# Streaming only the real columns in each tap of a sequential nine-tap convolution

## The chip, the cores and the metric

The program runs on the 8 cores of one Trainium2 chip, as one launch. Each core has its own engines: TensorE (PE) for matmuls, VectorE (DVE), ScalarE (ACT), GpSimd (POOL) and SyncE (SP), which issues most of the DMAs. The metric is the device time of the slowest core, in microseconds. A time that is given for a kernel is the median of its runs.

## The reference

Four layers follow each other on one image of 128 channels by 96 rows by 96 columns, in fp32, and each is `x = x + layer(group_norm(x))`: a neighbourhood attention, a message scan, a 3x3 convolution, and a deformable convolution. The change is in the second layer alone. With `xs` the 96 rows of the normalised image, each `[128 channels, 96 columns]`, it computes

```python
def f(s):
    y = conv1d(s, conv_w, padding=[(4, 4)])          # 128 -> 128 channels, 9 taps along the row
    return relu(y * scale + shift)
def step(carry, old_slice):
    new = f(carry) + old_slice
    return (new, new)
_, ys = scan(step, xs[0], xs[1:])                    # down the rows
new = concatenate([xs[:1], ys])
_, ys2 = scan(step, new[-1], new[:-1], reverse=True) # and up again
out = concatenate([ys2, new[-1:]])
```

Row k + 1 needs row k complete, so there are 95 steps down and 95 steps up, 190 in all, and none of them can begin before the one ahead of it has ended. The padding of 4 on both sides means that tap t of output column w reads input column w + t - 4, which is zero where it lies outside 0 to 95.

## The kernel before, in words

The first three layers are computed in full by every core; only the last one is split over the cores. The message scan is therefore the same 190 steps on each core, with nothing to share.

The image of this layer stands in a tile `pad`, viewed as `rows[channel, row, 104]`: 96 columns with 4 zero columns ahead and 4 behind. VectorE writes these zeros once, ahead of the scan. In the profile's rows `pad` is this view, `w1T` the weights of the nine taps (scaled ahead of time), `ps` the accumulators in PSUM and `ones` with `shiftd` a pair whose product is the shift.

One step is `message` in TensorE's program and `add_row` in VectorE's:

- TensorE first puts the shift into the bank (line 1325: two matmuls, one for output channels 0 to 63 and one for 64 to 127, `start=True` over all 96 columns). This needs no row, so it runs ahead of the wait.
- It then waits on `row_new`, and issues for each of nine taps and each of the two halves of output channels one matmul in fp32 (line 1333), 18 in all. Tap t streams `rows[:, src, t:t + 96]` and adds into all 96 columns of the bank. Both halves of a tap stream the same columns, each through its own 64 columns of the array.
- The last matmul counts up `row_ps`. VectorE waits for that, and one instruction (line 1651) takes the maximum of the bank and zero, adds the old row and writes the new row in place. That counts up `row_new`, and TensorE goes on.

The two sides use banks 0 and 1 in turn. The order is that of the written program; no planner is involved. On the way up VectorE also adds each finished row to the image `XG` (line 1666) and takes its statistics (line 1668), behind the instruction that the next step waits for. In the first 14 steps up, TensorE also transposes weights for later layers (line 1146), ahead of the wait on `row_new`.

Of the kernel before, what the change touches and what calls it, by code (L numbers as in the profile page):

```python
# [22 lines left out]
C, H, W = 128, 96, 96  # L23
# [119 lines left out]
def build_program(nc, d, consts, first, qmask, kmask, xq, kparts, qparts, values, out):  # L143

    with ExitStack() as ctx:
        def sb(name, shape, dt=F32):
            return ctx.enter_context(nc.sbuf_tensor(name, shape, dt))
# [10 lines left out]
        w1T = sb("w1T", [C, TAPS, C])  # L158
# [15 lines left out]
        ps = ctx.enter_context(nc.psum_tensor("ps", [C, 8, 512], F32))  # L174
# [10 lines left out]
        rows = pad[:].rearrange("p (h w) -> p h w", w=RP)  # L185
# [948 lines left out]
        def _(pe):  # L1134
            mm = nc.tensor.matmul
# [6 lines left out]
            def transpose_weights(n):  # L1142
                src, dst, m, width = JOBS[n]
                for w, col in src:
                    k = w.shape[0]
                    i = nc.tensor.transpose(ps[:, job_bank(n), col:col + k], w, ident[0:k, 0:k])
                i.then_inc(S["wt_ps"], 1)
# [173 lines left out]
            def message(k, bank, src, job=None):  # L1321

                halves = [slice(64 * e, 64 * e + 64) for e in range(2)]
                for o in halves:
                    mm(ps[o, bank, 0:W], shiftd[:, o], ones[:], start=True, stop=False)
                if job is not None:
                    if job - EARLY >= 4:
                        pe.wait_ge(S["wt_ev"], job - 2)
                    transpose_weights(job)
                pe.wait_ge(S["row_new"], k)  # L1330
                for t in range(9):
                    for o in halves:
                        m = mm(ps[o, bank, 0:W], w1T[:, t, o], rows[:, src, t:t + W], start=False, stop=(t == 8))  # L1333
                m.then_inc(S["row_ps"], 1)
            message(0, 0, slice(0, 1))
            for pair in range((H - 2) // 2):
                i = pair * 2 + 1
                message(i, 1, bass.ds(i, 1))
                message(i + 1, 0, bass.ds(i + 1, 1))
# [13 lines left out]
            for hh in range(2):  # L1353
                m = mm(ps[:, 5 + hh, :], sqT[:, 4, :], Fmap[:, 512 * hh:512 * hh + 512], start=True, stop=True)
# [27 lines left out]
            for n, (lo, k) in enumerate(ARM_ROWS):  # L1382
                pe.wait_ge(S["xg_ready"], n + 1)
                src = xg[:, W * lo:W * (lo + k)]
# [534 lines left out]
```

## Time and profile before

| | us |
|---|---|
| median of 3 runs | 1253.75 (1244.46 to 1254.86) |
| the profiled execution | 1255.27 |
| its span, slowest core (core 3) | 1253.4 |
| spans of its 8 cores | 1240.9 to 1253.4 |
| TensorE busy in the span | 1115.4 (89%) |
| VectorE busy in the span | 778.5 (62%) |
| the matmuls of the taps, line 1333, busy | 326.8 |

The page's time line has 40 slices of 31 us. The scan is in slices 13 to 25: TensorE is busy at nine tenths there, VectorE at one tenth on the way down and three on the way up, and the other engines and the DMAs do next to nothing. A matmul's own duration in a row is from its issue to the arrival of its last result, and neighbours overlap; what a stream of matmuls costs is the distance between their starts.

### The profile page before, as it was taken

What the parts mean: (1) busy time and instruction counts of PE and PEld (TensorE: products, weight loads), DVE (VectorE), ACT (ScalarE), POOL (GpSimd) and SP (SyncE); (2) the same over time, 40 slices, a digit from 0 to 9 for tenths busy, and PEclk for the clock granted to TensorE, in tenths of its full rate; (3) what the DMA queues carried; (4) which work ended last, traced back from release to release, by engine and by line L of the source; (5) the groups of instructions that cost most, each with busy time, mean ns of one, the idle gap of its engine ahead of it and who ended that gap; (6) DMA issues with size and microseconds to landing.
All of it is one profiled execution on the core that took longest, in us unless ns stands there. A gap on an engine that the chain in (4) does not pass through costs nothing.

```text
span 1253.4 us, 36400 instructions; the slowest of 8 cores (1240.9 to 1253.4 us)
## 1 busy us (share of the span) xinstructions
PE 1115.4 (89%) x15964; PEld 971.4 (77%) x15964; DVE 778.5 (62%) x1233; ACT 456.8 (36%) x923; POOL 468.1 (37%) x485
## 2 busy tenths in 40 slices
PE   0885999999979999999999997999669999999997
PEld 0653888888868888888888885555469999999996
DVE  7854788888761111112333335655579999999996
ACT  1444788888773000001100001000145555556542
POOL 2446685232114200001000001545256777777751
PEclk9897999999889999999999998999889999999998
DMA  9489677878723000000000000000000000000000
GB/s 244 104 168 209 128 147 152 169 147 154 136 72 127 3 3 2 3 3 3 2 3 3 3 2 2 1 1 1 0 1 1 1 2 1 7 1 2 8 1 7
DMA packets 60709, 63.27 MB, mean 50 GB/s; under 512 B 15527, under 2 KB 56337, under 8 KB 60039
## 3 DMA queue, kind: packets, MB, share of 16 engines
q1 hardware_dynamic: 53015, 56.57, 20.9%
q10 hardware_dynamic: 7040, 3.02, 1.2%
q8 instruction: 126, 2.06, 0.7%
q0 software_dynamic: 496, 1.35, 0.5%
q14 instruction: 32, 0.26, 0.1%
HBM read 50.24 MB, written 10.69 MB: 49 GB/s over the span
## 4 chain that ended last, share of the span: by engine, by line
PE 79%; DVE 8%; issue 5%; DMA 3%; SPq 1%; ACT 1%; DVEq 1%; POOL 1%; ACTq 0%; POOLq 0%
PE ps L1333 26%; PE ps L1452 15%; PE ps L1369 8%; PE ps L1437 6%; PE ps L1270 5%; PE ps L1257 5%; DVE pad L1651 4%; PE ps L1185 3%; PE ps L1245 3%; PE ps L1300 2%; DMA XG<-in_x 1%; PE ps L1295 1%; PE ps L1466 1%; PE ps L1402 1%; DMA work<-kparts 1%
## 5 line engine op out<-in xcount | busy, mean ns | idle before, releaser
L1333 PE MATMUL ps<-pad,w1T 128*64 128x96 f32 x6840 | 326.8, 249 | 34.0 <-DVE pad L1651 34.0
L1333 PEld LDWEIGHTS ps<-pad,w1T 128*64 128x64 f32 x6840 | 291.1, 137 | 68.8 <-DVE pad L1651 67.0
L1452 PE MATMUL ps<-Fwin,pad 128*128 128x176 f32 x1296 | 220.1, 316 | 9.0 <-issue 6.5
L1651 DVE SCALAR_TENSOR_TENSOR pad<-ps,pad 128x96 f32<-128x96 f32 x190 | 49.0, 258 | 284.0 <-PE ps L1333 284.0
L1452 PEld LDWEIGHTS ps<-Fwin,pad 128*128 128x128 f32 x1296 | 196.1, 192 | 11.1 <-issue 8.1
L813 POOL TENSOR_TENSOR pad<-pad 128x768 f32<-128x768 f32 x108 | 160.3, 1485 | 87.2 <-PE ps L1437 66.2
L1090 ACT ACTIVATE pad<-ps 128x384 f32<-128x384 f32 x216 | 94.4, 489 | 89.4 <-PE ps L1437 89.1
L729 POOL TENSOR_TENSOR work<-pad 128x392 f32<-128x392 f32 (+1 forms) x52 | 49.2, 976 | 195.4 <-DVE pad L1537 195.4
L845 ACT ACTIVATE tiny<-tiny 128x1 f32<-128x1 f32 x4 | 0.8, 203 | 300.9 <-DVE tiny L1528 300.9
L1602 DVE TENSOR_REDUCE pad<-ps 128x8 f32<-128x968 f32 x72 | 83.6, 1161 | 40.0 <-PE ps L1245 40.0
L1437 PE MATMUL ps<-cst,pad 128*128 128x128 f32 x693 | 98.0, 277 | 6.3 <-DVE pad L1835 4.4
L1437 PEld LDWEIGHTS ps<-cst,pad 128*128 128x128 f32 x693 | 84.8, 143 | 8.3 <-DVE pad L1835 4.7
L1607 DVE TENSOR_TENSOR work<-ps,pad 128x968 f32<-128x968 f32 x72 | 84.0, 1167 | 5.3
L682 POOL TENSOR_TENSOR XG<-pad,XG 128x128 f32<-128x128 f32 x72 | 32.8, 455 | 136.2 <-ACT pad L973 136.2
L983 ACT ACTIVATE pad<-ps 121x512 f32<-121x512 f32 x144 | 78.2, 596 | 13.7 <-PE ps L1257 7.3
L1270 PE MATMUL ps<-pad 121*64 121x17 f32 x2304 | 81.2, 212 | 0.3 <-ACT pad L983 0.2
L1270 PEld LDWEIGHTS ps<-pad 121*64 121x64 f32 x2304 | 74.1, 139 | 9.2 <-issue 0.9
L1257 PE MATMUL ps<-cst,work 128*121 128x128 f32 x576 | 79.7, 282 | 0.0
L966 ACT ACTIVATE work<-work 128x968 f32<-128x968 f32 x72 | 72.2, 1002 | 8.6 <-DVE work L1607 8.6
L1857 DVE TENSOR_TENSOR wcmT<-ps,wcmT 128x1056 f32<-128x1056 f32 x54 | 67.7, 1254 | 8.7 <-PE ps L1452 7.7
L1857 DVE TENSOR_TENSOR w2T<-ps,wcmT 128x1056 f32<-128x1056 f32 x54 | 67.9, 1258 | 4.3 <-PE ps L1452 1.5
L1257 PEld LDWEIGHTS ps<-cst,work 128*121 128x121 f32 x576 | 69.1, 185 | 0.9
(228 smaller groups left out, 1635.3 us busy)
## 6 DMA issues: line engine op xcount, KB each, us to landing
pad<-qparts SPq DMA_DIRECT2D x72, 192.0 KB, 5.2
pad<-values SPq DMA_DIRECT2D x132, 64.3 KB
XG<-in_x SPq DMA_DIRECT2D x4, 1152.0 KB, 12.0
qparts<-work SPq DMA_DIRECT2D x12, 384.0 KB, 6.3
XG<-in_x SPq DMA_DIRECT2D x12, 384.0 KB, 4.1
work<-in_L_conv_feat_s SPq DMA_DIRECT2D x1, 4096.0 KB
work<-kparts SPq DMA_DIRECT2D x36, 96.0 KB, 6.4
qparts<-work SPq DMA_DIRECT2D x12, 192.0 KB, 4.3
```

Source lines behind the costliest of these rows:

```text
L813: nc.gpsimd.tensor_tensor(PR[c % 2].rearrange("p (s a b) -> p s a b", a=WA, b=WB), HU[par][:, sl, :].unsqueeze(3).broadcast_to([C, CH, WA, ...
L1090: nc.scalar.activation(dst, src, ACT.Copy).then_inc(S["t_ev"], 1)
L1257: i = nc.tensor.transpose(ps[0:KEYS, 4 + j, 128 * q:128 * q + 128], Sx[n % 2][:, 4 * j + q], ident)
L1270: i = mm(ps[64 * e:64 * e + 64, 6 + n % 2, 256 + VW * h:256 + VW * h + VW], PT[0:KEYS, 128 * h + 64 * e:128 * h + 64 * e + 64], VT[n % VBU ...
L1333: m = mm(ps[o, bank, 0:W], w1T[:, t, o], rows[:, src, t:t + W], start=False, stop=(t == 8))
L1369: m = mm(ps[:, 4 * par + k, 0:384], wt, rows2[par][:, k, :, x:x + W], start=(x == 0), stop=(x == 2))
L1437: i = nc.tensor.transpose(ps[0:rows_out, 6 + k % 2, 128 * j:128 * j + 128], s, ident)
L1452: i = mm(ps[:, 3 * (c % 2) + j // 2, 256 * (j % 2):256 * (j % 2) + WINS * CPG], PTS[(2 * c + j // 3) % 4][0:WK, 128 * (j % 3):128 * (j % 3 ...
L1602: V.tensor_reduce(smax[par], sc, AX.X, ALU.max)
L1607: V.tensor_tensor(Sx[par], sc, smax[par].unsqueeze(2).broadcast_to([C, HEADS, KEYS]), ALU.subtract).then_inc(S["s_sub"], 1)
L1651: V.scalar_tensor_tensor(out=rw, in0=ps[:, bank, 0:W].unsqueeze(1), scalar=0.0, in1=rw, op0=ALU.max, op1=ALU.add).then_inc(S["row_new"], 1)
L1857: V.tensor_tensor(GM[c % 2].rearrange("p (s c w) -> p s c w", s=CH, w=WINS), ps[:, 3 * (c % 2):3 * (c % 2) + 3, :].rearrange("p b (s n) -> ...
```

## The change

A tap other than the middle one reads up to four zero columns, on one side. The change narrows each tap to the output columns whose input is real: for tap t the columns from `lo = max(0, 4 - t)` to `hi = 96 - max(0, t - 4)`. Taps 0 to 8 so stream 92, 93, 94, 95, 96, 95, 94, 93 and 92 columns, and write as many, from column 4, 3, 2, 1, 0, 0, 0, 0 and 0 of the bank on. The number of matmuls, their weights, their order, the waits and the counts stay, and so does every other engine's work.

```diff
@@ message, in TensorE's program
                 pe.wait_ge(S["row_new"], k)
                 for t in range(9):
+                    lo, hi = max(0, 4 - t), W - max(0, t - 4)
                     for o in halves:
-                        m = mm(ps[o, bank, 0:W], w1T[:, t, o], rows[:, src, t:t + W], start=False, stop=(t == 8))
+                        m = mm(ps[o, bank, lo:hi], w1T[:, t, o], rows[:, src, t + lo:t + hi], start=False,
+                               stop=(t == 8))
                 m.then_inc(S["row_ps"], 1)
```

On TensorE the first step of the scan reads so in the kernel before (the tiles are named above; `gn_dve_apply` and `l1diag` tell that the layer's input is there):

```order
L1325 MATMUL ps<-ones,shiftd 64x96 [waits l1diag,gn_dve_apply]
L1325 MATMUL ps<-ones,shiftd 64x96
L1333 MATMUL ps<-pad,w1T 64x96 [waits row_new]
L1333 MATMUL ps<-pad,w1T 64x96 x17
L1325 MATMUL ps<-ones,shiftd 64x96 x2
```

And in the changed kernel:

```order
L1325 MATMUL ps<-ones,shiftd 64x96 [waits l1diag,gn_dve_apply]
L1325 MATMUL ps<-ones,shiftd 64x96
L1334 MATMUL ps<-pad,w1T 64x92 [waits row_new]
L1334 MATMUL ps<-pad,w1T 64x92
L1334 MATMUL ps<-pad,w1T 64x93 x2
L1334 MATMUL ps<-pad,w1T 64x94 x2
L1334 MATMUL ps<-pad,w1T 64x95 x2
L1334 MATMUL ps<-pad,w1T 64x96 x2
L1334 MATMUL ps<-pad,w1T 64x95 x2
L1334 MATMUL ps<-pad,w1T 64x94 x2
L1334 MATMUL ps<-pad,w1T 64x93 x2
L1334 MATMUL ps<-pad,w1T 64x92 x2
L1325 MATMUL ps<-ones,shiftd 64x96 x2
```

There are still 18 matmuls behind the same wait; only their widths differ.

## Rows read from the trace of the kernel before

**Rows 1.** Spans and granted TensorE clocks: cores 2 and 3, both dies.

```profile
core 2: 1240.9 us, clock 0.972
core 3: 1253.4 us, clock 0.964
...
die 0 (median of its cores): 1246.4 us, clock 0.968
die 1 (median of its cores): 1246.3 us, clock 0.969
```

**Rows 2.** The page's chain that ended last, shares of the span by line.

```profile
PE ps L1333 26%; PE ps L1452 15%; PE ps L1369 8%; PE ps L1437 6%; PE ps L1270 5%; PE ps L1257 5%; DVE pad L1651 4%; PE ps L1185 3%; PE ps L1245 3%; PE ps L1300 2%; DMA XG<-in_x 1%; PE ps L1295 1%; PE ps L1466 1%; PE ps L1402 1%; DMA work<-kparts 1%
```

**Rows 3.** Line 1333: xcount, duration ns min/median/max, first and last start.

```profile
L1333 PE MATMUL ps<-pad,w1T x6840: 243/245/419, 373.5 to 772.1; 128*64 128x96 f32 x196
```

**Rows 4.** Line 1651 as in rows 3; timeline, way down (start, us, xcount, idle before).

```profile
L1651 DVE SCALAR_TENSOR_TENSOR pad<-ps,pad x190: 257/258/259, 376.6 to 772.4; 128x96 f32<-128x96 f32 x190
...
501.70 0.26 DVE L1651 SCALAR_TENSOR_TENSOR pad<-ps,pad 128x96 f32<-128x96 f32 x1 [1.81 <-PE ps L1333]
502.02 1.52 PEld L1333 LDWEIGHTS ps<-pad,w1T 128*64 128x64 f32 x36 [0.38 <-DVE pad L1651]
502.02 1.71 PE L1333 MATMUL ps<-pad,w1T 128*64 128x96 f32 x36 [0.20 <-DVE pad L1651]
503.48 0.23 PEld L1325 LDWEIGHTS ps<-ones,shiftd 128*64 128x64 f32 x4
503.56 0.33 PE L1325 MATMUL ps<-ones,shiftd 128*64 128x96 f32 x4
503.77 0.26 DVE L1651 SCALAR_TENSOR_TENSOR pad<-ps,pad 128x96 f32<-128x96 f32 x1 [1.81 <-PE ps L1333]
```

**Rows 5.** Timeline, TensorE: the first two records of that step's taps.

```profile
502.02 0.30 PE L1333 MATMUL ps<-pad,w1T 128*64 128x96 f32 x2 [0.20 <-DVE pad L1651]
```

**Rows 6.** Timeline, TensorE at full clock: streams of other widths, the columns as above.

```profile
200.29 1.11 PE L1270 MATMUL ps<-pad 121*64 121x17 f32 x32
...
799.74 3.71 PE L1369 MATMUL ps<-work,w2T 128*128 128x384 f32 x11
...
1000.45 1.96 PE L1452 MATMUL ps<-Fwin,pad 128*128 128x176 f32 x12
...
915.78 1.14 PE L1402 MATMUL ps<-stats,bandB 128*108 128x192 f32 x6
```

**Rows 7.** Durations of one such matmul by line, ns min/median/max, as in rows 3.

```profile
L1270 PE MATMUL ps<-pad x2304: 177/210/291, 125.2 to 364.7; 121*64 121x17 f32 x192
...
L1369 PE MATMUL ps<-work,w2T x144: 485/485/978, 783.1 to 878.4; 128*128 128x384 f32 x144
...
L1452 PE MATMUL ps<-Fwin,pad x1296: 312/313/659, 937.3 to 1238.8; 128*128 128x176 f32 x186
...
L1402 PE MATMUL ps<-stats,bandB x24: 325/325/325, 899.6 to 921.9; 128*108 128x192 f32 x24
```

**Rows 8.** Who waited for line 1651 on TensorE: us, times.

```profile
PEld ps L1333: 67.0, 175
PE ps L1333: 34.0, 174
```

**Rows 9.** Timeline, first steps up, where weights are transposed.

```profile
581.12 0.26 DVE L1651 SCALAR_TENSOR_TENSOR pad<-ps,pad 128x96 f32<-128x96 f32 x1 [1.04 <-PE ps L1333]
581.17 0.55 PE L1146 MATMUL ps<-cst,work 128*128 128x128 f32 x3
581.65 1.71 PE L1333 MATMUL ps<-pad,w1T 128*64 128x96 f32 x36
```

**Rows 10.** Timeline, way up: all of VectorE's work of one step.

```profile
640.01 0.26 DVE L1651 SCALAR_TENSOR_TENSOR pad<-ps,pad 128x96 f32<-128x96 f32 x1 [1.12 <-PE ps L1333]
640.37 0.26 DVE L1666 TENSOR_TENSOR XG<-XG,pad 128x96 f32<-128x96 f32 x1
640.70 0.26 DVE L1668 BATCH_NORM_STATS2 stats<-XG 128x6 f32<-128x96 f32 x1
```

**Rows 11.** Windows of the scan: length, busy of PE, PEld, DVE, ACT, POOL, PEclk, DMA share, GB/s.

```profile
380.00:574.00 194.00, 175.83 (x3760) 158.33 (x3760) 24.48 (x95) 7.69 (x8) 23.47 (x21) 1.00 0.04 14
574.00:607.00 33.00, 33.00 (x613) 29.39 (x609) 11.55 (x43) 9.09 (x23) 3.86 (x9) 1.00 0.01 2
607.00:770.00 163.00, 147.60 (x3157) 132.88 (x3156) 61.26 (x237) 0.00 (x0) 0.00 (x0) 1.00 0.01 3
```

**Rows 12.** Timeline, first steps of the scan, and the page's clock digits (PEclk).

```profile
373.50 3.09 PE L1333 MATMUL ps<-pad,w1T 128*64 128x96 f32 x36
...
376.96 2.63 PE L1333 MATMUL ps<-pad,w1T 128*64 128x96 f32 x36
...
PEclk9897999999889999999999998999889999999998
```

## Prediction

> **What bounds the kernel now.** I first look at how even the cores are. Both dies have the same median span and clock, and single cores lie 1240.9 to 1253.4 us apart [rows 1], so nothing below is special to core 3. The chain that ended last gives the matmuls of the taps the largest share, 26%, and the VectorE instruction that answers them another 4% [rows 2]. The scan is a dependent loop, so its cost is its period. The timeline shows the period as the distance of two VectorE instructions: 501.70 to 503.77, 2.07 us [rows 4]. Inside it lie 0.26 us of VectorE, 0.06 us from its end to TensorE's start, 1.71 us of tap matmuls, and 0.04 us until VectorE starts. Nothing else is on this ring: the shift matmuls sit in VectorE's shadow, and VectorE idles 1.81 us of each period, waiting for the taps. TensorE waits for VectorE in 175 of the 190 steps [rows 8]. So a nanosecond off the tap stream is a nanosecond off the step, if the stream is paced by its columns. That is the question.
>
> **What paces the stream.** A step has 18 matmuls but 36 records, 6840 in all for 190 steps [rows 3]: each fp32 matmul leaves two passes. The first two records start as good as together (both lie in one 0.30 us [rows 5]), since the halves of output channels use different columns of the array; so the 36 records are 18 pairs. From the end of the first pair to the end of the last are 1.71 - 0.30 = 1.41 us, and over 17 gaps that is 83 ns a pair at 96 columns.
>
> Other streams at the same granted clock give the law. I take the stream's length less one duration, over the gaps [rows 6, 7]: 384 columns (3.71 - 0.485) / 10 = 322.5 ns; 192 columns (1.14 - 0.325) / 5 = 163 ns; 176 columns (1.96 - 0.313) / 11 = 149.7 ns. Between 176 and 384 columns one column costs (322.5 - 149.7) / 208 = 0.831 ns, and 2.5 to 3.5 ns are left over at each width. For 96 columns this law gives 79.8 + 3 = 83 ns, which is what the pairs show. So a pair costs what one full-width pass costs, and it sits on the line of columns. The one tiled stream with few columns, 17 of them, shows (1.11 - 0.21) / 15 = 60 ns a pair, far above its columns' 14 ns: this is the floor where something other than the columns (the weight loads are the candidate) takes over. The changed taps need 92 x 0.831 + 3 = 79 ns at least, still 19 ns above that floor.
>
> **The change part by part.** *Columns removed:* over nine taps 4 + 3 + 2 + 1 + 0 + 1 + 2 + 3 + 4 = 20, in two passes 40 columns per step, the halves being beside each other and so not counted twice. 40 x 0.831 = 33.2 ns a step. The last tap is 92 wide, so its last result comes earlier too; that is in the 40. *Steps:* 190 x 33.2 ns = 6.3 us. The steps up that also transpose weights (14 of them) are paced by TensorE with no wait for VectorE, and there the taps stand in full too: VectorE's row is ready at 581.38 and the taps start at 581.65, behind the transposes [rows 9]. They gain the same. The first two steps ran at a lower clock, with 3.09 and 2.63 us for the taps [rows 12]; they gain at most twice as much, 0.1 us in sum. *One doubt inside it:* in the first pair of each step the second weight load is not hidden yet, as the longer first duration shows (0.30 against 0.245 us [rows 3, 5]). If that load and not the first pass sets the second pair's start, 4 columns per step are lost, 190 x 3.3 ns = 0.6 us, and 5.7 us remain. *Weights, waits, counts:* the same number and order, so nothing is added. *Late next:* on the way up VectorE has 0.95 us of work per step, from 640.01 to 640.96, and then idles 1.12 us of 2.07 [rows 10]; shorter by 0.03 it still waits for TensorE. ACT and POOL do 8 and 23 us in the 194 us down and nothing in the last 163 us up [rows 11], so nothing else ends the stage. *Behind the scan* everything begins 6.3 us earlier and is unchanged in itself.
>
> *The unknown cost:* the new taps write to PSUM from columns 4, 3, 2 and 1 on. The trace shows no 96-wide accumulation with such a start. On the read side it does: tap t already reads from column t, and the durations of all 6840 records lie at 243 to 245 ns in the lower half [rows 3], so an odd start of the read costs nothing to see. On the write side, the 17-column outputs stand one behind another, every second one at an odd column, but up to 60 - 17 = 43 ns would be hidden there beneath the floor. So the bounds are zero (a gain is excluded, it is the same write moved) and, if an odd start halved the rate, 78 ns for each of the four odd pairs in a step (taps 1 and 3, two passes). I take zero: the law of columns holds at 0.831 ns, and the read side is indifferent. The access here stays contiguous, and no row of this trace shows the case; read strictly, the rule makes rival B.
>
> **The sum.** Against the profiled execution's own time: 1255.3 - 6.3 = 1249.0 us. That execution lies 1.5 us above the median of the runs shown, so against the median it is 1253.75 - 6.3 = 1247.5 us, a ratio of 0.995. I take 1247.5. About 1% is what a measurement of this kernel can tell from no change, since its runs alone span 1244.46 to 1254.86.
>
> **The rivals.**
> *A: the stream is paced only partly by its columns.* Through the two tiled streams alone, 17 columns at 60 ns and 96 at 83 ns, a straight line has a slope of 0.29 ns a column; 40 columns then give 11.6 ns a step and 2.2 us, so 1251.5 us. If the pairs were paced by something else altogether, the gain is 0 and the time 1253.75. For it speaks that these are the only rows with two halves of fp32; against it that 96 columns sit on the full-width line to a nanosecond. The Trainium skill ("TensorE: Matmul & The Clock Gate", Back-to-back issue gap) says that in a real stream of weight loads and matmuls both set the spacing; by that rule this rival would hold, and the trace bears it out at 17 columns but not at 176 to 384. Chance 0.12.
> *B: odd write starts cost time, and the kernel is slower.* The place is taps 1 and 3, four pairs a step, 760 in all. It decides from 33.2 / 4 = 8.3 ns a pair, where the gain is gone; 25 ns each make the kernel 1% slower (760 x 25 = 19 us, less 6.3), and the halved rate 760 x 78 = 59 us, so 1307 us. Chance 0.05, with 0.03 of it over 1%.
> *C: the granted clock falls in the scan,* where TensorE now has less to stream. At the lower of the two levels (1.2 instead of 2.4 GHz) the step's taps take about 3.09 us instead of 1.71 [rows 12], 190 x 1.4 = 260 us if it held throughout. Against it: the clock was 1.00 in all three windows of the scan, with gaps of 0.20 us in each step [rows 4, 11], and the gaps stay as they are. Chance 0.01.
> *D: the change does not narrow what is streamed.* The program's instructions show 92 to 96 columns and the same count, so it does; no chance of its own.
>
> **How the numbers follow.** The forecast, 5.7 to 6.4 us off, has 0.82. What moves the measured time more is which cores draw a short clock loss elsewhere: spans of one execution differ by 12.5 us with mean clocks of 0.964 to 0.972 [rows 1], and the runs by 10. Under the forecast the runs before, shifted, are 1238.2 to 1248.6; under rival A they end at 1254.9. The range 1240 to 1255 takes in both, and leaves out the luckiest draw and rival B. Faster by over 1% needs 12.5 us: the forecast plus a lucky draw of 6, 0.08. Slower by over 1%: B's 0.03, C's 0.01 and an unlucky draw under A, 0.04 in sum. Within 1%: 0.88.
>
> **What would show it.** The tap matmuls of a step, 1.71 us now, should take 1.68, with 36 records; the period 2.035 us instead of 2.07; the scan from its first to its last row written 389.5 us instead of 395.8 (376.6 to 772.4 [rows 4]); VectorE's idle time in a step down 1.78 instead of 1.81 us. Under A the taps still take 1.70 or 1.71. Under B the distances between pairs behind taps 1 and 3 stand out. The prediction is wrong if the stage shortens by 6 us but the whole does not, which would put the loss into the clock behind the scan.

## The result, and the profile after

| | before | changed |
|---|---|---|
| median of 22 runs each | 1248.20 us | 1243.48 us |
| ratio, with its 95% interval | | 0.9953 (0.9937 to 0.9969) |
| span of the profiled execution, slowest core | 1253.4 us | 1240.5 us |
| the scan on core 3, first to last row written | 395.8 us | 389.3 us |

The change takes 0.5% off by this ratio, 5.9 us on the base of 1248.2. The two medians differ by 4.7 us: the ratio is taken without the few executions in which a whole die ran at a lower clock. The two spans differ by more, 12.9 us, but only 6.5 us of that is in the scan; 4.2 us lie ahead of it and 2.3 us behind it, where the change does nothing and where the cores of one execution differ as much (before, their first rows are written at 368.6 to 377.3 us). So the reading goes by the stage. First the spans and clocks of the changed kernel, as in [rows 1]:

```profile
core 0: 1233.8 us, clock 0.970
...
core 3: 1240.5 us, clock 0.966
```

Its chain that ended last, by line, as in [rows 2] (line 1333 is now 1334, line 1651 is 1653):

```profile
PE ps L1334 26%; PE ps L1454 15%; PE ps L1371 8%; PE ps L1439 6%; PE ps L1270 5%; PE ps L1257 4%; DVE pad L1653 4%; PE ps L1185 4%; PE ps L1245 3%; PE ps L1300 2%; DMA XG<-in_x 1%; PE ps L1468 1%; PE ps L1295 1%; DMA qparts<-work 1%; SPq L522 1%
```

And the tap line and the line of the row's write, with durations, first and last start, as in [rows 3, 4]:

```profile
L1334 PE MATMUL ps<-pad,w1T x6840: 242/244/413, 369.4 to 761.4; 128*64 128x92 f32 x45, 128*64 128x93 f32 x44, 128*64 128x94 f32 x44, 128*64 128x95 f32 x43
...
L1653 DVE SCALAR_TENSOR_TENSOR pad<-ps,pad x190: 256/258/258, 372.4 to 761.7; 128x96 f32<-128x96 f32 x190
```

The chain has the shape it had, with the same 26% in the taps [rows 2]. The records are as many as before, 6840, and their widths show the change. One step down on the timeline:

```profile
501.65 0.26 DVE L1653 SCALAR_TENSOR_TENSOR pad<-ps,pad 128x96 f32<-128x96 f32 x1 [1.78 <-PE ps L1334]
501.96 1.49 PEld L1334 LDWEIGHTS ps<-pad,w1T 128*64 128x64 f32 x36 [0.38 <-DVE pad L1653]
501.96 1.67 PE L1334 MATMUL ps<-pad,w1T 128*64 128x92 f32 x36 [0.20 <-DVE pad L1653]
...
503.68 0.26 DVE L1653 SCALAR_TENSOR_TENSOR pad<-ps,pad 128x96 f32<-128x96 f32 x1 [1.78 <-PE ps L1334]
```

The taps take 1.67 us instead of 1.71 [rows 4], VectorE waits 1.78 instead of 1.81 us, and TensorE's own wait, 0.20 us, is what it was: nothing grew in place of what was removed. The median period over the steps down is 2.033 us against 2.068, 35 ns less. Times 190 that is 6.6 us; the scan is shorter by 5.8 to 7.5 us on single cores, 6.5 on core 3. From 375 us on the clock in the scan was 1.00, as before (columns as in [rows 11]):

```profile
375.00:560.00 185.00, 167.12 (x3643) 150.00 (x3641) 23.46 (x91) 7.68 (x8) 23.46 (x21) 1.00 0.06 19
600.00:755.00 155.00, 140.13 (x3056) 125.83 (x3054) 58.98 (x228) 0.00 (x0) 0.00 (x0) 1.00 0.01 3
```

The sharpest view is the distance between the starts of neighbouring pairs, averaged over the steps of core 3. It is 79.2 ns behind a pair of 92 columns, 80.0 behind 93, 80.8 behind 94, 81.7 behind 95 and 82.5 behind 96: 0.833 ns a column and 2.5 ns left over, up the taps and down again. Behind the first pair of a step the distance is 130.1 ns; it was 133.4.

### The profile page after: what moved, and what is told of

It is laid out like the page before. It is cut to its first block, busy times and chain, and to the rows that moved or that the text cites. A ratio compares the mean times of both kernels' runs of the same rounds, so it can differ in the third digit from the quotient of the medians.

```text
span 1240.5 us, 36400 instructions; the slowest of 8 cores (1233.8 to 1240.5 us)
## 1 busy us (share of the span) xinstructions
PE 1106.2 (89%) x15964; PEld 963.5 (78%) x15964; DVE 776.9 (63%) x1233; ACT 457.3 (37%) x923; POOL 465.3 (38%) x485
## 4 chain that ended last, share of the span: by engine, by line
PE 78%; DVE 8%; DMA 4%; issue 4%; SPq 3%; DVEq 1%; ACT 1%; POOL 1%; POOLq 0%; ACTq 0%
PE ps L1334 26%; PE ps L1454 15%; PE ps L1371 8%; PE ps L1439 6%; PE ps L1270 5%; PE ps L1257 4%; DVE pad L1653 4%; PE ps L1185 4%; PE ps L1245 3%; PE ps L1300 2%; DMA XG<-in_x 1%; PE ps L1468 1%; PE ps L1295 1%; DMA qparts<-work 1%; SPq L522 1%
## 5 line engine op out<-in xcount | busy, mean ns | idle before, releaser
L1334 PE MATMUL ps<-pad,w1T 128*64 128x95 f32 (+4 forms) x6840 | 320.2, 248 | 34.2 <-DVE pad L1653 34.1
L1334 PEld LDWEIGHTS ps<-pad,w1T 128*64 128x64 f32 x6840 | 285.8, 138 | 69.0 <-DVE pad L1653 67.2
```

Of the source, the lines that this page charges most:

```text
L1334: m = mm(ps[o, bank, lo:hi], w1T[:, t, o], rows[:, src, t + lo:t + hi], start=False, stop=(t == 8))
```

## The experiments

**The right side alone, and the left side alone.** Each removes half of the columns that the change removes, and only the left one moves the start of a write.

```diff
-lo, hi = max(0, 4 - t), W - max(0, t - 4)
+lo, hi = 0, W - max(0, t - 4)        # right side alone
+lo, hi = max(0, 4 - t), W            # left side alone
```

> Half of the change: only taps 5 to 8 are narrowed (95 to 92 columns), on the right side, so every write still starts at column 0. 10 columns in two passes, 20 x 0.833 = 16.7 ns a step. If the columns pace the pairs: period 2.052 us, scan 392.6 us instead of 395.7, 3.2 us less. If something else paced them partly (0.29 ns a column): 5.8 ns a step, 1.1 us in all. What odd write starts cost does not show here, so if they cost something this half gains more than the left one.

> The other half: only taps 0 to 3 are narrowed, on the left side, so their writes start at columns 4, 3, 2 and 1 of the bank. The same 20 columns, 16.7 ns a step. If an odd start of the write costs nothing: period 2.052 us, scan 392.6 us, the same as with the right side alone. If it cost x ns for a pair of passes, the period is 4x longer than that (taps 1 and 3, two passes each), and those four distances stand out.

The line of the row's write in each, right side first:

```profile
L1653 DVE SCALAR_TENSOR_TENSOR pad<-ps,pad x190: 256/257/259, 380.5 to 772.5; 128x96 f32<-128x96 f32 x190
```

```profile
L1653 DVE SCALAR_TENSOR_TENSOR pad<-ps,pad x190: 257/258/259, 371.5 to 763.3; 128x96 f32<-128x96 f32 x190
```

The scan takes 392.0 and 391.8 us, and the median period is 2.050 us in both, against 2.068 before and 2.033 with both. So each side gives half of the gain, and the side with the moved writes gives as much as the other. On the left side the distances behind taps 1 and 3 are 80 and 82 ns, on the law. The single times of the two, 1254.29 and 1262.55 us, say nothing on this: in the second, cores 0 and 1 lost some 20 us in the last layer, far behind the scan (see the last section).

**Odd write starts with nothing else changed.**

```diff
-mm(ps[o, bank, 0:W], shiftd[:, o], ones[:], start=True, stop=False)
+mm(ps[o, bank, 1:W + 1], shiftd[:, o], ones[:], start=True, stop=False)
-m = mm(ps[o, bank, 0:W], w1T[:, t, o], rows[:, src, t:t + W], ...)
+m = mm(ps[o, bank, 1:W + 1], w1T[:, t, o], rows[:, src, t:t + W], ...)
-in0=ps[:, bank, 0:W]
+in0=ps[:, bank, 1:W + 1]
```

> The kernel before, with every matmul of the scan (the shift too) writing columns 1 to 96 of its bank instead of 0 to 95, and VectorE reading them there; widths stay at 96. If an odd start costs nothing: period 2.068 us and scan 395.7 us as before. If an odd start cost x ns a pair, the period grows by 18x: 0.15 us at the 8.3 ns from which the change would have gained nothing, 1.4 us if the rate were halved.

```profile
L1651 DVE SCALAR_TENSOR_TENSOR pad<-ps,pad x190: 256/257/259, 380.5 to 775.6; 128x96 f32<-128x96 f32 x190
```

The scan takes 395.1 us with a median period of 2.068 us. All 18 tap matmuls of each step write from an odd column here, and not a nanosecond of it is seen (the distance of pairs is 82.7 ns as before), nor on VectorE's read of the bank (257 ns). Rival B is excluded, by a test with 36 odd passes a step where the change has eight.

**Where the columns stop to pace the pairs.** Every tap streams n columns.

```diff
-m = mm(ps[o, bank, 0:W], w1T[:, t, o], rows[:, src, t:t + W], ...)
+m = mm(ps[o, bank, 0:n], w1T[:, t, o], rows[:, src, t:t + n], ...)
```

> Every tap streams 80 columns (0 to 79); the others get the shift alone, so that part of the sum is left out. If the columns pace the pairs: 80 / 1.2 + 2.5 = 69.2 ns a pair, 18 x 13.3 = 0.24 us a step, period 1.83 us, scan and whole kernel 45.6 us shorter. If a smooth mixture with the floor of 60 ns: 78 ns a pair, 0.08 us a step, 16 us.

> Every tap streams 64 columns (0 to 63) instead of 96; columns 64 to 95 of each row get the shift alone, so that part of the scan's sum is left out. Where the columns pace the pairs, 64 / 1.2 + 2.5 = 55.8 ns would follow; the floor of two tiled weight loads that 17-column matmuls showed is 60 ns. With a hard floor (the larger of the two counts): 60 ns a pair, 18 x 22.5 = 0.41 us a step, period 1.66 us, scan some 78 us shorter, and the whole kernel by as much. With columns alone: 56 ns, period 1.59, 91 us. With a smooth mixture of both (0.29 ns a column): 73 ns a pair, period 1.90, 32 us.

> Every tap streams 48 columns (0 to 47), the others get the shift alone. Columns alone would give 42.5 ns a pair; a hard floor of 60 ns gives the same pairs as 64 columns or nearly, so the scan is then no shorter than there but for the last matmul's own 13 ns a step (2.5 us). If the floor is not hard, it is shorter by up to 18 x 13.3 = 0.24 us a step, 46 us.

One step's taps with 80 columns, with 64, and with 48:

```profile
501.47 1.47 PE L1333 MATMUL ps<-pad,w1T 128*64 128x80 f32 x36 [0.20 <-DVE pad L1651]
```

```profile
501.23 1.27 PE L1333 MATMUL ps<-pad,w1T 128*64 128x64 f32 x36 [0.19 <-DVE pad L1651]
```

```profile
501.21 1.25 PE L1333 MATMUL ps<-pad,w1T 128*64 128x48 f32 x36 [0.18 <-DVE pad L1651]
```

| columns | distance of pairs | first distance in a step | period | scan, slowest core |
|---|---|---|---|---|
| 96 (before) | 82.7 ns | 133.4 ns | 2.068 us | 395.8 us |
| 80 | 69.3 ns | 120.0 ns | 1.828 us | 351.5 us |
| 64 | 58.3 ns | 106.7 ns | 1.629 us | 314.7 us |
| 48 | 58.3 ns | 93.4 ns | 1.615 us | 311.7 us |

The law of columns holds down to 80 and then meets a hard floor, 58.3 ns; there is no smooth mixture. Rival A is excluded: it wanted 78 ns at 80 columns. The floor is 58.3 and not the 60 that I had read off the 17-column stream, because that figure had longer distances in it (79.5 ns behind the first pair and 67 ns behind the fourth). From 64 to 48 columns a step still gains 14 ns, but not where I expected it: the last matmul's own time is 222 ns in both, as the median of all records is, and the whole gain is in the first distance.

```profile
L1333 PE MATMUL ps<-pad,w1T x6840: 216/222/367, 368.8 to 685.4; 128*64 128x64 f32 x196
```

```profile
L1333 PE MATMUL ps<-pad,w1T x6840: 202/222/339, 368.8 to 682.4; 128*64 128x48 f32 x196
```

The first distance settles the doubt that the prediction kept open: it falls by 13.3 ns for every 16 columns even down to 48, so the columns of the first pair count in full, and no 0.6 us are lost there. And the gain arrives: 44 us less in the scan with 80 columns go with spans of 1194.8 to 1203.9 us, where the kernel before had 1240.9 to 1253.4 [rows 1].

**One matmul of 128 output channels instead of two of 64,** with all columns and with the narrowed taps.

```diff
-halves = [slice(64 * e, 64 * e + 64) for e in range(2)]
+halves = [slice(0, C)]
```

> The kernel before, with one matmul of all 128 output channels for each tap instead of two of 64: 9 matmuls, 18 records. If the columns pace these passes too: 82.5 ns each, period 2.07 us as before. If the load of 128 weight columns sets a floor (the shortest distance that a full-width stream with 128 weight columns shows is 109 ns, at 128 streamed columns, so it may lie anywhere up to there): up to 18 x 26.5 = 0.48 us a step more, scan up to 91 us longer.

> The changed kernel, with one matmul of all 128 output channels for each tap. Against the same without narrowed taps: 6.3 us less in the scan if the columns pace the full-width passes, nothing if the load of 128 weight columns does. This tells whether the change's gain depends on the halves.

The timeline of a step with 96 columns:

```profile
502.42 2.08 PEld L1333 LDWEIGHTS ps<-pad,w1T 128*128 128x128 f32 x18 [0.29 <-DVE pad L1651]
502.42 2.25 PE L1333 MATMUL ps<-pad,w1T 128*128 128x96 f32 x18
```

With narrowed taps, a step down and a later step up:

```profile
501.72 4.15 PE L1334 MATMUL ps<-pad,w1T 128*128 128x92 f32 x18
...
899.98 2.25 PE L1334 MATMUL ps<-pad,w1T 128*128 128x92 f32 x18
```

Full-width passes come 111.7 ns apart at 96 columns, where the columns would allow 82.5. The scan takes 491.6 to 499.1 us by core, about 100 us more than with halves. The steps up with narrowed taps have 2.596 us against 2.599: the narrowing is worth nothing there but 3 ns, again in the first distance (187 and 183 ns). The gain of the change thus rests on the halves, which bring the floor from 112 down to 58 ns.

That this floor is the load of the weights is argued and not shown, as no run changes the load alone. What speaks for it are two streams of the last layer in the kernel before, both with 128 weight columns and 128 streamed columns:

```profile
L1466 PEld LDWEIGHTS ps<-w1T,wdT x162: 186/192/333, 991.9 to 1249.7; 128*128 128x128 f32 x162
...
L1437 PEld LDWEIGHTS ps<-cst,pad x693: 139/141/231, 932.4 to 1245.3; 128*128 128x128 f32 x174
```

Line 1466 multiplies, its loads take 192 ns each like those of the full-width taps, and its passes come 111.7 ns apart, as they do at 92 to 96 columns. Line 1437 transposes, its loads take 141 ns, and its passes come 109.2 ns apart, which is what 128 columns cost by the law.

What no rival here expected is the step down: 4.15 us instead of 2.25. Windows of the same kernel, down and up (columns as in [rows 11]), then of the one with 96 columns:

```profile
380.00:780.00 400.00, 400.00 (x1780) 385.90 (x1778) 22.80 (x89) 7.68 (x8) 23.37 (x21) 0.50 0.01 4
820.00:1030.00 210.00, 200.81 (x1642) 188.58 (x1642) 62.53 (x242) 4.95 (x15) 0.00 (x0) 1.00 0.01 1
```

```profile
400.00:600.00 200.00, 190.15 (x1540) 177.54 (x1540) 19.84 (x77) 0.00 (x0) 9.48 (x15) 1.00 0.00 1
```

The granted clock stood at 0.50, which is 1.2 GHz, for 437 to 440 us on all eight cores, from just ahead of the scan until the weight transposes of the way up; with 96 columns it was back at 1.00 after 10 to 27 us. The kernel took 1551.52 us (the median of three; 1529.62 in the profiled execution), the one with 96 columns 1352.37 in its single execution. This is rival C's mechanism, in a neighbour of the changed kernel. Two runs looked for its cause.

**A filler matmul in each step of that kernel.**

```diff
+if job is None:
+    mm(ps[:, 6, 0:W], shiftd[:], ones[:], start=True, stop=True)   # nothing reads bank 6
```

> The narrowed taps with full-width matmuls, which ran 437 us of the scan at the lower clock (0.50), with one more full-width matmul of 96 columns per step into an unused bank, ahead of the wait, where TensorE otherwise idles about 0.3 us. If the low clock came from TensorE streaming too little in that kernel: clock 1.00 in the scan and a period of 2.596 us as in its steps up, so a scan of about 492 us instead of 672. If the low clock has another cause (the narrow writes, say), it stays, and the scan is 672 us or more.

```profile
380.00:780.00 400.00, 400.00 (x1877) 400.00 (x1877) 22.00 (x86) 7.68 (x8) 23.34 (x21) 0.50 0.01 5
```

The clock stayed at 0.50, now for 457 to 461 us, and the steps grew from 4.50 to 4.69 us. Of the two outcomes named beforehand it is the second: one more matmul of 96 columns per step, ahead of the wait, does not bring the clock back, though a step then streams more in all than in the full-width kernel with 96 columns, which ran at 1.00.

**Equal widths of 94 columns, full width.**

```diff
-m = mm(ps[o, bank, 0:W], w1T[:, t, o], rows[:, src, t:t + W], ...)
+m = mm(ps[o, bank, 0:94], w1T[:, t, o], rows[:, src, t:t + 94], ...)
```

> Full-width matmuls again, each streaming and writing 94 columns from column 0 on (columns 94 and 95 of each row get the shift alone, so that part of the sum is left out). That is the mean width of the narrowed taps, 93.8, with equal widths and no moved write. If the low clock of the narrowed full-width kernel comes with the smaller number of columns: clock 0.50 through the steps down here too, period 4.50 us, scan some 670 us. If it comes with unequal widths or moved writes: clock 1.00 but for the first 10 to 27 us, period 2.60 us, scan 492 to 499 us as with 96 columns.

```profile
380.00:780.00 400.00, 400.00 (x1780) 385.52 (x1778) 22.71 (x89) 7.68 (x8) 23.33 (x21) 0.50 0.01 2
```

Clock 0.50 again for 437 to 440 us on every core, and steps of 4.50 us. So neither unequal widths nor moved writes are needed for it: a kernel that differs from the one at full clock only by 94 instead of 96 columns in each tap shows it. Why the filler does not undo it, and with it the cause, is open.

**Fillers outside the scan.** The clock falls in every kernel here around the waits between layers. The changed kernel, with matmuls that nothing reads in those waits (the edit in short, without the waits that it puts ahead of some of them):

```diff
+def fill(bank, k):
+    for _ in range(k):
+        mm(ps[:, bank, 0:W], shiftd[:], ones[:], start=True, stop=True)
+fill(4, 12); gn_mean(1); fill(4, 10)    # around the start of the scan
+fill(4, 16); gn_mean(2)                 # behind the scan, and fill(4, 9) behind the two y matmuls
+fill(3, 22); gn_mean(3); fill(3, 6)     # behind the 3x3 convolution, then fill(3, 5) and fill(3, 8)
+fill(0, 30)                             # ahead of the last pixels_first
```

> The changed kernel with matmuls that nothing reads (128 channels x 96 columns, some 0.22 us each) in TensorE's waits outside the scan: 22 around the start of the scan, 25 between it and the 3x3 convolution, 41 around the start of the last layer and 30 ahead of its last transposes. If they keep the granted clock at 1.00 there: the first two steps of the scan at 2.03 instead of 3.4 and 2.7 us, the first 3x3 matmuls at 323 instead of 644 ns, in sum 5 to 9 us less than the changed kernel, 1231 to 1240 us. If the waits and not the clock set those stretches, no difference; if a filler delays what follows it, 1 to 3 us more.

> The changed kernel once more beside the one before, on the chip of the run above: ratio 0.995, 6.3 us less in the scan.

The filled kernel's timeline at the start of the scan and of the 3x3 convolution:

```profile
362.61 2.45 PE L1140 MATMUL ps<-ones,shiftd 128*128 128x96 f32 x20
365.56 0.39 PE L1332 MATMUL ps<-ones,shiftd 128*64 128x96 f32 x4 [0.51 <-DVE pad L1554]
365.78 1.62 PE L1341 MATMUL ps<-pad,w1T 128*64 128x92 f32 x36
...
766.24 2.84 PE L1380 MATMUL ps<-work,w2T 128*128 128x384 f32 x6 [2.18 <-POOL work L729]
```

Its windows around the four places:

```profile
362.00:375.00 13.00, 11.35 (x214) 10.44 (x216) 3.80 (x13) 6.99 (x2) 0.00 (x0) 1.00 0.90 290
755.00:785.00 30.00, 27.33 (x125) 18.15 (x122) 22.46 (x41) 4.44 (x4) 15.42 (x16) 0.94 0.00 1
860.00:885.00 25.00, 23.02 (x137) 19.29 (x136) 13.96 (x35) 3.65 (x7) 4.56 (x10) 0.93 0.00 1
905.00:930.00 25.00, 18.92 (x139) 18.24 (x138) 21.46 (x40) 12.32 (x34) 15.25 (x15) 0.93 0.00 1
```

The same windows of the changed kernel in that comparison (the same times, but not the same points of the work: its first row is written at 376.8 us, that of the filled kernel at 367.5):

```profile
362.00:375.00 13.00, 6.39 (x81) 5.39 (x81) 5.76 (x17) 7.40 (x11) 1.36 (x3) 0.68 0.34 120
755.00:785.00 30.00, 22.32 (x228) 14.96 (x227) 20.81 (x45) 4.44 (x4) 10.33 (x8) 0.89 0.00 1
860.00:885.00 25.00, 16.06 (x43) 8.95 (x42) 13.77 (x34) 2.92 (x5) 4.32 (x8) 0.81 0.00 0
905.00:930.00 25.00, 15.13 (x86) 14.19 (x85) 19.51 (x51) 12.76 (x36) 14.68 (x19) 0.79 0.00 0
```

The first step of the scan has 1.62 us of taps instead of about 3. Between 345 and 1100 us the eight cores of the changed kernel spend 37.5 to 44.4 us each at 0.50, those of the filled kernel 6.8 to 17.1 us. The spans in these two executions are 1233.5 to 1242.5 us and, with fillers, 1229.6 to 1233.2 us, 4.9 us less by the median core. Some 30 us less at the low clock so give about 5 us: TensorE waits in part of these stretches anyway (in the changed kernel's last two windows it is busy 16 and 15 of 25 us).

The times of whole runs are harder to read. With fillers the ratio to the kernel before is 0.9904 (0.9862 to 0.9946), and the median of 12 runs is 1242.12 us, just outside the 1231 to 1240 that I expected. The changed kernel beside it had 0.9992 (0.9943 to 1.0040) and a median of 1257.0. But in 9 of its 12 executions, and in 4 of the 12 with fillers, some cores had a mean clock about 0.02 or more below the others', mostly one or two pairs of neighbours like the pair in the last section, and these cores set the time. In the other executions the medians are 1244.4 (three) and 1241.2 us (eight). So the 15 us between the two medians are not what the fillers give: 3 to 5 us are, by these figures. Whether fillers make such executions rarer is open, and so is how much of the 0.9904 comes from that. The changed kernel's second comparison holds 0.9953 in its interval, and no gain as well; its scan was 388.2 us on seven cores and 388.9 on the eighth, so the gain in the stage came back in full.

## Why the prediction was right, point by point

**The bound.** Right. The loop of taps and one VectorE instruction sets the stage, and what came off the taps came off the period, with no wait grown.

**What paces the pairs.** Right, and now shown and not only argued: 0.83 ns a column from 96 down to 80, a hard floor below. What makes the floor stays argued. The reading that carried it was to take the distances of full-width streams [rows 6, 7] as the law for tiled pairs. The floor was put at 60 ns and is 58.3.

**The terms.** 33.2 ns a step were forecast, 35 measured by the medians of the periods. The small surplus, 1 to 2 ns, comes from the kernel before: its distances are 82.7 ns on average and not 82.5, since four of the sixteen behind the first are 84 to 85.5 ns. The same pattern is in the 80-column kernel and in the wide part of each one-sided kernel, and it is gone where widths change from tap to tap. Its cause is open. The 0.6 us held back for the first pair were not lost: its distance fell by 3.3 ns, four columns' worth. The scan was forecast at 389.5 us and took 389.3.

**The unknown cost.** Zero was taken, and zero is what the test with odd starts throughout shows. (The 60 - 17 = 43 ns in its working takes columns for nanoseconds; by the law 17 columns are 14 ns. Nothing hangs on it.) The rule of the Trainium skill ("PSUM — Partial Sum Buffer", Specifications) on 8-byte cachelines and non-contiguous access does not reach to a contiguous write that starts at an odd fp32 column: 395.1 us of scan with it, 395.8 without. By the Trainium skill ("TensorE: Matmul & The Clock Gate", Back-to-back issue gap), both weight loads and matmuls set the spacing. The runs here agree if the floor is the loads, and then the larger of two counts decides: 58.3 ns or the columns' time with halves, 111.7 ns with full width.

**The whole.** The ratio was forecast at 0.995 and is 0.9953. The absolute time, 1243.48 against 1247.5, is 4 us lower because the three runs shown had a median of 1253.75 where 22 have 1248.2: the base lies 5.5 us lower, and the medians differ by 4.7 where 6.3 was forecast. That the sum's total stands is read from the scan, and not from the whole. The range held it.

**The rivals.** A and B are excluded. C did not happen: with halves the clock was 1.00 through the scan but for its first 2 to 6 us, and even with 48 columns it was so but for short stretches in the first 17 us. But the reason given against it, that the gaps remain as they are, was no reason. In the full-width form the gaps hardly changed either (at clock 1.00 TensorE is busy 95% of a window with 96 columns and 96% with narrowed taps), and the clock stood at 0.50 for 437 to 440 us. What kept C away here is a fact that the trace before did not contain, and a chance of 0.01 was bolder than its rows allowed.

## What to carry to other kernels

Before costing narrower matmuls, find which of two counts the distance of starts sits on: the streamed columns, or a floor below which they don't matter (here most likely the load of the weights). Only above that floor is a column worth anything, but for those of the first pass behind a wait, and splitting the output channels into halves side by side lowered the floor here. In a loop that depends on itself, the stage's period and the distances of starts, averaged over the steps, resolve a gain of 0.5% that whole runs barely show. Read the granted clock of every variant of a dense stage, since a small cut in the stream went here, in one form of the kernel, with a loss far greater than what it saves.

## What the runs showed of the hardware that was not expected

- With full-width fp32 matmuls, the kernel with 96 streamed columns in each tap had a granted clock of 1.00 after 10 to 27 us, and the one with 94 stood at 0.50 for 437 to 440 us, on all eight cores: 2.60 against 4.50 us a step, scans of 491.6 to 499.1 against 672.3 to 674.2 us. The cause is open.
- An fp32 matmul that writes PSUM from an odd column on costs the same as one from column 0 (period 2.068 us in both).
- The distance of starts has a floor of 58.3 ns for a pair of fp32 passes with 64 output channels each, and of 111.7 ns for one pass with 128.
- Some executions had a third granted clock, 0.81, on some cores, for about 28 and 119 us in the last layer: cores 0 and 1 with the left side alone and with 64 columns, cores 6 and 7 with 48 columns, and all four cores of die 0 in the full-width kernel with 94. With the left side alone, a window of core 0, then one of core 2, which shares its die:

```profile
935.00:1050.00 115.00, 114.47 (x708) 113.21 (x707) 96.34 (x80) 55.71 (x134) 74.95 (x72) 0.81 0.00 1
```

```profile
935.00:1050.00 115.00, 112.58 (x837) 111.24 (x836) 110.61 (x91) 66.85 (x161) 84.24 (x81) 1.00 0.01 3
```

In 115 us core 0 did 708 matmuls and core 2 did 837. From the last row of the scan to the end core 0 took 496.8 us and core 2 477.1. The Trainium skill ("TensorE: Matmul & The Clock Gate", Part 1) tells of a clock of 13/16 for the whole die once three of its cores run dense matmuls. The level is the same here, and in one execution the whole die had it, but in three others only two cores of four, though all eight cores work on this layer in every one.
